# A mixing block and a mixture-of-experts block on one core: halves of the projection weights kept in scratch, a ring of seven places, another order of reading in the heads' sums

### What does this kernel compute?

```python
# first block, channel mix (its sums run beside the heads)
kc = square(relu(shift(xc) @ Wck))          # 512 -> 2048, "up"
vc = kc @ Wcv                               # 2048 -> 512, "down"
out1 = x2 + sigmoid(xc @ Wcr) * vc
# second block
attn = softmax(where(causal, q @ k.T * 32**-0.5, -inf))   # per head, 16 heads of 32
h = attn @ v
x = xn + h @ Wo.T                           # "proj"
out2 = x + moe(rmsnorm(x) * w_ln2)          # 8 experts, top 2, inner width 1024
out = x_in + out1 + out2
```

### What was edited?

The halves of the projection's weights are stored in scratch once, as those of up and down are, and loaded for the later sequences. After the last block that is split, the weights of the sums go through a ring of seven places of 128 x 2 x 512 (four old, three new), and each block's end loads the next four that are free. Within a sum the high halves of a and o are read in the first eight matmuls, and the low halves in the last four; before, each place's three matmuls stood together. The turn of the maxima moves from behind the first matmuls of step 4t+4 to the end of step 4t+3, on TensorE and on ScalarE. On SyncE the load of a head's slot is issued ahead of the loads of a step's later pieces.

```diff
--- before.py
+++ after.py
@@ -1515,9 +1515,23 @@
     sums_before = [k - ups_before[k] for k in range(PIECES + 1)]
     adds_before = [sum(o[0] == "proj" or o[0] == "down" and o[2] == CHUNKS - 1 for o in order[:k])
                    for k in range(PIECES + 1)]
-    split = [w for w in slices if w[0] == "proj" or w[1] == 0]
+    split = [w for w in slices if w[1] == 0]
     split_at = {w: n for n, w in enumerate(split)}
-    down_blocks = [o[0:3] for o in order if o[0] != "up" and o[3] == 0]
+    sum_blocks = [o[0:3] for o in order if o[0] != "up" and o[3] == 0]
+    kept_blocks = [o for o in sum_blocks if not o[1]]
+    in_place = [o for o in sum_blocks[:sum_blocks.index(kept_blocks[-1])] if o[1]]
+    ring_blocks = sum_blocks[sum_blocks.index(kept_blocks[-1]) + 1:]
+    assert len(in_place) == 1 and in_place[0][0] == "down"
+    PLACES = DEEP + RAW // 2
+
+    def place_of(block, q):
+
+        return (DEEP + ring_blocks.index(block) * DEEP + q) % PLACES if block in ring_blocks else q
+
+    loads = [(o, q) for o in in_place + ring_blocks for q in range(DEEP)]
+    load_turn = {}
+    for o, q in loads:
+        load_turn[o, q] = 1 + sum(place_of(*w) == place_of(o, q) for w in load_turn)
     proj_at = [order.index(("proj", b, 0, 0)) for b in range(B)]
     assert proj_at[B - 1] == pieces_before(STEPS)
 
@@ -1556,6 +1570,9 @@
             return ctx.enter_context(nc.semaphore("hd_" + name))
 
         buffers.lend(buffers.OVER_STREAMS, behind=streams.SLOTS * 2 * S)
+        with ExitStack() as lent:
+            lent.enter_context(nc.sbuf_tensor("hd_behind_halves", [P, streams.SLOTS * 2 * S], F32))
+            more_halves = lent.enter_context(nc.sbuf_tensor("hd_more_halves", [P, RAW // 2, 2, H], F32R))
         streams.tensors(nc, ctx, "hd_kept")
         qk, raw, x_hi, x_lo = streams.qk, streams.raw, streams.x_hi, streams.x_lo
         q2, k2 = qk[:, :, 0, :], qk[:, :, 1, :]
@@ -1586,6 +1603,10 @@
         buffers.lend(buffers.OVER_DOWNS)
         down = sb("down", [P, DEEP, 2, H], F32R)
         down_hi, down_lo = down[:, :, 0], down[:, :, 1]
+
+        def halves(place):
+            return down[:, place] if place < DEEP else more_halves[:, place - DEEP]
+
         acc = sb("acc", [P, TT, H])
         gate = sb("gate", [P, 2, H])
         buffers.lend(buffers.OVER_ROWS)
@@ -1636,7 +1657,7 @@
         up_kept = [sem(f"up_kept{m}") for m in range(DEEP)]
         down_kept = [sem(f"down_kept{m}") for m in range(DEEP)]
         up_in = [sem(f"up_in{m}") for m in range(DEEP)]
-        down_in = [sem(f"down_in{m}") for m in range(DEEP)]
+        down_in = [sem(f"down_in{n}") for n in range(PLACES)]
         relu_ready = sem("relu_ready")
         a_full = sem("a_full")
         a_hi_ready = sem("a_hi_ready")
@@ -1698,8 +1719,8 @@
                 if kind == "up":
                     sp.dma_start(d["up_halves"][c * DEEP + m],
                                  up[:, m].rearrange("p u k n -> p (u k n)").bitcast(F32)).then_inc(up_kept[m], 16)
-                if kind == "down":
-                    sp.dma_start(d["down_halves"][c * DEEP + m],
+                else:
+                    sp.dma_start(d["down_halves" if kind == "down" else "o_halves"][c * DEEP + m],
                                  down[:, m].rearrange("p u n -> p (u n)").bitcast(F32)).then_inc(down_kept[m], 16)
 
             def follow_split(n):
@@ -1718,16 +1739,31 @@
                     sp.dma_start(up[:, m].rearrange("p u k n -> p (u k n)").bitcast(F32),
                                  d["up_halves"][c * DEEP + m]).then_inc(up_in[m], 16)
 
+            def load_half(block, q):
+                kind, b, c = block
+                place = place_of(block, q)
+                sp.dma_start(halves(place).rearrange("p u n -> p (u n)").bitcast(F32),
+                             d["down_halves" if kind == "down" else "o_halves"][c * DEEP + q]).then_inc(down_in[place], 16)
+
             def load_next_downs(k):
-                at = down_blocks.index(order[k][0:3]) + 1
-                kind, b, c = down_blocks[at] if at < len(down_blocks) else ("none", 0, 0)
-                if kind == "down" and b:
+                block = order[k][0:3]
+                at = sum_blocks.index(block) + 1
+                if at < len(sum_blocks) and sum_blocks[at] in in_place:
                     sp.wait_ge(sum_done, sums_before[k] + 1)
-                    for m in range(DEEP):
-                        if b == 1 and c == 0:
-                            sp.wait_ge(down_kept[m], 16 * CHUNKS)
-                        sp.dma_start(down[:, m].rearrange("p u n -> p (u n)").bitcast(F32),
-                                     d["down_halves"][c * DEEP + m]).then_inc(down_in[m], 16)
+                    for q in range(DEEP):
+                        sp.wait_ge(down_kept[q], 16 * (kept_blocks.index(block) + 1))
+                        load_half(sum_blocks[at], q)
+                elif block == kept_blocks[-1]:
+                    sp.wait_ge(sum_done, sums_before[k] + 1)
+                    for q in range(DEEP):
+                        sp.wait_ge(down_kept[q], 16 * len(kept_blocks))
+                    for n in range(PLACES):
+                        load_half(ring_blocks[n // DEEP], n % DEEP)
+                elif block in ring_blocks:
+                    first = ring_blocks.index(block) * DEEP + PLACES
+                    sp.wait_ge(sum_done, sums_before[k] + 1)
+                    for n in range(first, min(first + DEEP, len(ring_blocks) * DEEP)):
+                        load_half(ring_blocks[n // DEEP], n % DEEP)
 
             def load_v(p):
                 b, half, c = pair_cols(p)
@@ -1770,11 +1806,14 @@
                     load_gate(*divmod(b * TT + m + 2, TT))
 
             for s in range(STEPS):
-                for k in pieces(s):
+                ks = pieces(s)
+                for k in ks[:1]:
                     follow(k)
                 if SLOTS <= s + 3 < N:
                     sp.wait_ge(turned_done, 3 * (s + 3 - SLOTS) + 3)
                     streams.load_slot(sp, s + 3)
+                for k in ks[1:]:
+                    follow(k)
                 if s % 2 == 0 and 2 <= s // 2 - 1 < N // 2:
                     sp.wait_ge(v_ready, s // 2 - 2)
                     load_v(s // 2 - 1)
@@ -1798,6 +1837,7 @@
                     experts.load_second(sp)
             sp.wait_ge(w_lo_ready, len(split))
             sp.wait_ge(up_done, ALL_UPS)
+            sp.wait_ge(sum_done, ALL_SUMS - DEEP)
             experts.sync(sp)
 
         @block.gpsimd
@@ -1900,7 +1940,7 @@
                     k = order.index((kind, b, c, 0))
                     if sums_before[k]:
                         act.wait_ge(sum_done, sums_before[k])
-                        act.wait_ge(down_kept[m], 16 * (c if kind == "down" else CHUNKS))
+                        act.wait_ge(down_kept[m], 16 * kept_blocks.index((kind, b, c)))
                     dst = down_hi[:, m, :]
                 act.activation(dst, raw[:, n % RAW, :], ACT.Copy).then_inc(w_hi_ready, 1)
 
@@ -2007,14 +2047,19 @@
                 if 0 <= i < N:
                     exps(i, 0)
                     exps(i, 1)
-                if s % SET == 0 and 0 < s <= N:
-                    max_row(s // SET - 1)
                 for k in ks[:1]:
                     begin(k)
                 if 0 <= i < N:
                     exps(i, 2)
                 for k in ks[:1]:
                     finish(k)
+                if i < 0 and s % SET == SET - 1:
+                    for k in ks[1:]:
+                        begin(k)
+                        finish(k)
+                    ks = ks[:1]
+                if s % SET == SET - 1 and s < N:
+                    max_row(s // SET)
                 if 1 <= i <= N and i % 2 == 0:
                     inverse_sums(i // 2 - 1)
                 if s % 2 == 0 and 0 <= s // 2 - 2 < N // 2:
@@ -2299,33 +2344,36 @@
                                x_lo[:, q, 1:S + 1], q == 0, q == HC - 1)
                 last.then_inc(up_done, 1)
 
-            def total(k, left_hi, left_lo, j, ready):
+            def total(k, left_hi, left_lo, ready_hi, ready_lo):
+                kind, b, c, j = order[k]
                 if k >= 2:
                     pe.wait_ge(*taken(k - 2))
                 cols = slice(j * P, (j + 1) * P)
+                bank = piece_bank(k)[:, :]
+                right = [halves(place_of((kind, b, c), q)) for q in range(DEEP)]
                 for q in range(DEEP):
                     if j == 0:
-                        ready(q)
-                    last = mm3(pe, piece_bank(k)[:, :], left_hi(q)[:, cols], left_lo(q)[:, cols], down_hi[:, q, :],
-                               down_lo[:, q, :], q == 0, q == DEEP - 1)
+                        if b == 0:
+                            pe.wait_ge(w_lo_ready, split_at[kind, b, c, q] + 1)
+                        else:
+                            pe.wait_ge(down_in[place_of((kind, b, c), q)], 16 * load_turn[(kind, b, c), q])
```

(44 more changed lines are left out.)

### Where does the old version spend its time?

The page is one execution under the profiler, slowest core; times in us unless marked ns, Lnnn a source line. Parts: engine busy times, 40 slices in busy tenths (PEclk is TensorE's granted clock), DMA queues, the critical chain, the costliest instruction groups (busy, mean ns, idle before and its releaser), DMA issues.

```text
span 1734.7 us, 26111 instructions
## 1 busy us (share of the span) xinstructions
PE 1623.8 (94%) x9014; PEld 1354.0 (78%) x9014; DVE 1021.1 (59%) x1980; ACT 916.6 (53%) x1649; POOL 482.7 (28%) x647
## 2 busy tenths in 40 slices
PE   3978899999989999999999899999999999999996
PEld 2756677877767777777768789898989898989895
DVE  6787743236665565565454655757565757575652
ACT  6465654334554655555643235656565656565652
POOL 4353420100211212211221312334342424252432
PEclk9989999999999999999999999999999999999998
DMA  6354576789897775984576565858585867676762
GB/s 233 107 166 153 206 221 174 231 257 317 244 284 188 208 209 141 267 234 125 160 228 213 211 192 192 284 199 270 199 276 200 271 220 251 236 242 227 246 229 25
DMA packets 119219, 370.12 MB, mean 213 GB/s; under 512 B 30175, under 2 KB 30175, under 8 KB 105378
## 3 DMA queue, kind: packets, MB, share of 16 engines
q1 hardware_dynamic: 98850, 329.36, 57.1%
q0 software_dynamic: 15696, 31.21, 9.8%
q10 hardware_dynamic: 4592, 8.52, 1.3%
HBM read 289.47 MB, written 85.72 MB: 216 GB/s over the span
## 4 chain that ended last, share of the span: by engine, by line
PE 66%; DVE 4%; DMA 3%; ACT 2%; issue 2%; SPq 1%; POOL 0%; DVEq 0%; ACTq 0%; POOLq 0%
PE bank L53 18%; PE bank L54 18%; PE bank L55 18%; PE bank L2283 4%; PE bank L2260 2%; PE bank L2248 2%; DMA st_qk<-hd_max_rows 1%; DVE ex_w_lo L2689 1%; PE bank L2792 1%; DMA st_qk<-scratch_qk 1%; DVE hd_a L2060 1%; DVE hd_down L2053 1%; PE bank L2352 1%; DMA scratch_rows_in<-hd_rows 1%; ACT ex_w_hi L2599 0%
## 5 line engine op out<-in xcount | busy, mean ns | idle before, releaser
L2689 DVE TENSOR_TENSOR ex_w_lo<-ex_stage,ex_w_hi 128x1024 fp32r<-128x1024 f32 x207 | 248.7, 1235 | 171.8 <-ACT ex_w_hi L2599 166.6
L2525 POOL TENSOR_TENSOR ex_a_lo<-ex_a,ex_a_hi 128x256 fp32r<-128x256 f32 x128 | 92.5, 745 | 293.2 <-ACT ex_a_hi L2621 293.1
L53 PE MATMUL bank<-ex_x_hi_a,ex_w_hi 128*128 128x256 f32 x512 | 144.8, 283 | 0.6 <-DVE ex_a L2727 0.6
L53 PE MATMUL bank<-ex_x_hi_b,ex_w_hi 128*128 128x256 f32 x512 | 144.6, 282 | 0.0
L55 PE MATMUL bank<-ex_x_hi_b,ex_w_lo 128*128 128x256 f32 x512 | 144.1, 281 | 0.0
L55 PE MATMUL bank<-ex_x_hi_a,ex_w_lo 128*128 128x256 f32 x512 | 144.1, 281 | 0.0
L54 PE MATMUL bank<-ex_x_lo_a,ex_w_hi 128*128 128x256 f32 x512 | 144.1, 281 | 0.0
L54 PE MATMUL bank<-ex_x_lo_b,ex_w_hi 128*128 128x256 f32 x512 | 144.0, 281 | 0.0
L2596 ACT ACTIVATE ex_w_hi<-ex_stage 128x1024 fp32r<-128x1024 f32 x134 | 133.8, 1048 | 1.2 <-DMA ex_stage<-in_w_moe 1.2
L2120 DVE CUSTOM_DVE_ANT_0 hd_masked<-bank,causal 128x512 bf16<-128x512 f32 (+3 forms) x256 | 114.6, 484 | 28.1 <-PE bank L2248 27.6
L53 PE MATMUL bank<-ex_w_hi,ex_a_hi 128*128 128x512 f32 x312 | 126.1, 404 | 0.3 <-DVE ex_w_lo L2689 0.3
(11 more groups left out here) (313 smaller groups left out, 4511.7 us busy)
## 6 DMA issues: line engine op xcount, KB each, us to landing
ex_stage<-in_w_moe SPq DMA_DIRECT2D x69, 1536.0 KB, 7.2
first_w<-in_w_moe SPq DMA_DIRECT2D x23, 1536.0 KB, 6.6
hd_up<-scratch_up_halves SPq DMA_DIRECT2D x48, 512.0 KB, 6.6
hd_down<-scratch_down_halves SPq DMA_DIRECT2D x48, 512.0 KB, 6.0
st_qk<-scratch_qk SPq DMA_DIRECT2D x64, 256.0 KB, 4.8
st_qk<-scratch_qk SPq DMA_DIRECT2D x128, 64.0 KB, 4.7
scratch_up_halves<-hd_up SPq DMA_DIRECT2D x16, 512.0 KB, 4.0
scratch_down_halves<-hd_down SPq DMA_DIRECT2D x16, 512.0 KB, 5.1
```

The costliest lines, as they stand in the source:

```text
L53: pe.matmul(out, lhsT=w_hi, rhs=x_hi, start=first, stop=False)
L2525: pool.tensor_tensor(a_lo[:, chunk.par, m, :], a[:, m, :], a_hi[:, chunk.par, m, :].bitcast(F32), ALU.subtract).then_inc(wide_lo_ready, 1)
L2689: return dve.tensor_tensor(dst, src, hi.bitcast(F32), ALU.subtract)
```

### How long did it take before?

| what | value |
|---|---|
| time, median of 3 | 1729.89 us |
| profiled execution, time | 1736.44 us |
| profiled execution, span | 1734.7 us |
| granted TensorE clock, mean | 0.981 |
| PE busy | 1623.8 us (94%) |
| DVE busy / ACT busy | 1021.1 us (59%) / 916.6 us (53%) |
| chain that ended last | PE 66%, DVE 4%, DMA 3%, ACT 2%, issue 2% |
| one matmul of the down-product (L53, L54, L55) | 412, 406, 404 ns |
| load of one place of down weights | 512 KB, 6.0 us to landing |
| one score matmul (L2248) / turned one (L2260), 290 to 980 us | 334 ns / 339 ns |
| split of one place, VectorE (L2053) / ScalarE (L1905) | 681 ns / 622 ns |
| low half of a, VectorE (L2099) | 691 ns |

### What happened to the run time?

New time over old: 0.9955, so close to no change.

| | before | after |
|---|---|---|
| time, median of 8 runs | 1729.74 us (1725.68 to 1730.82) | 1722.7 us (1719.1 to 1725.32) |
| ratio to before | | 0.9955, 95% interval 0.9941 to 0.9968 |
| profiled execution, span | 1734.7 us | 1719.3 us |
| granted TensorE clock, mean | 0.981 | 0.985 |
| first score matmul to last turned one | 378.2 to 887.4, 509.2 us | 376.7 to 870.6, 493.9 us |

A forecast was written before the change was run, and what follows sets the result against it. TensorE was taken to bound the heads' stage, so only its waits and lost clock could be won. Gains of 5 + 1.5 + 1.5 + 2 + 0.5 = 10.5 us, less 1 us for new waits, gave 9.5 us: 1720.5 us, range 1711 to 1729.

The forecast's parts named there:

- The bound: Heads' stage, 290 to 980 us: TensorE bounds it; only its waits, some 31 us, and clock lost behind them can be won.
- The projection's splits and the ring: Twelve splits (0.68 us) leave VectorE and as many ScalarE: 0.5 us gain; no gain from the ring.
- The maxima: Heads' stage: turned a step earlier, their DMA starts 2 to 3 us earlier, winning 5 of 6.3 us of TensorE waits.
- The slot and the clock: Heads' stage, full queues: earlier slot loads and fewer stops give back 1.5 us of wait and 2 us of clock.
- Low halves last: Sums: low half needed 0.8 us later, high half 1.2 us earlier; wins 1.5 of 5.2 us of waits.
- New waits: Waits the change adds, place not named: 1 us taken off the summed gain.
- The rival: Seven-place first fill delays slot loads, high halves bind at most down blocks, clock dips: costs 8 us, 1738 us; slower 0.07.

The follow-up runs named there:

- The mixed order: Kernel after without SyncE's last wait, sums reading three places' high halves, their low halves, then the fourth's high and low: 1714.59 us, 0.991 of before.

### Why was the prediction right on the time and wrong on its terms?

The prediction was 1720.5 us, 9.5 us below before, with a range of 1711 to 1729; measured were 1722.7 us, a ratio of 0.9955 (0.9941 to 0.9968), 7 to 8 us. The main cause of the gain is the one that it priced at 0.5 us; that the total came out near the measured time all the same is luck. Twelve splits of the projection's weights are gone from VectorE and ScalarE, and seven places let the stored halves be loaded ahead. With all other parts of the change but not these two, the kernel took 0.9977 of before (0.9966 to 0.9988); with them, and without the wait for the very last sum that the change adds on SyncE, 0.9927 (0.9899 to 0.9955). That is 0.0050, 8.6 us, more than the whole net result. Against it stands a loss of 5.0 us in one new wait, which nothing in the prediction named.

- **The bound: right.** It said that only TensorE's waits in the heads' stretch, and the clock behind them, can be won. The matmuls stayed at 9014, the stretch from the first score matmul to the last turned one fell from 509.2 to 493.9 us in the profiled pair (some 4 to 8 us of this is the long execution of before), and the expert stage from its second tile on stayed at 688 us.
- **The projection's splits and the ring, 0.5 us: mis-sized by a factor of more than ten.** The argument was that no load of down weights stood among TensorE's waits. That was true and beside the point: what stood there before were not loads but splits, three or four in a row on VectorE. The list of TensorE's waits hid them as "issue" (3.1 us) and as waits for the low half of o (1.5 us), which VectorE computes behind them. The chain of waits of the kernel before showed them as they are:

```profile
669.96 0.69 DVE hd_a L2060
670.65 1.97 DVE hd_down L2053 x4
...
673.58 0.79 DVE hd_o_lo L2140
```

  TensorE was busy 8.16 of the 10 us from 670 us there, and 9.89 of the 10 us from 660 us in the kernel after. The same chain has two more such entries, three splits at 810 us and four at 902 us, where TensorE was busy 8.81 and 7.22 us of ten. By the start times of the low halves of a, the kernel without kept halves and ring falls 6.7 us behind the one with them at these three projections, and 3.3 us more between 500 and 531 us. There no split of a later sequence is in the way; what goes away there are loads of the projection's unsplit weights on SyncE's queue, and whether they are the reason was not tested. Kept halves by themselves bring nothing: with them but four places the kernel took 1730.27 us, no better than before (1.0004), since 6.3 us of waits for the stored halves took the splits' place. Seven places with the projection still split for each sequence were not run; that TensorE had no wait for a stored down half in the kernel before speaks against a gain from them.
- **The maxima, 5 us of 6.3 us: mis-sized.** The waits vanished as said. But turning the maxima early in the kernel before brought 0.9 us (0.9995, not to be told from nothing), and turning them late again in the kernel after without SyncE's last wait cost 2 us. TensorE comes earlier to the next thing that is not there: with the maxima turned early alone, its waits for VectorE's row maxima were 7.0 us, against 5.7 us before and 4.8 us in another kernel with late maxima. The sum of a wait in the list is not what its removal brings.
- **The slot and the clock, 1.5 + 2 us: right in sum, with a condition.** Putting the old order of the slot loads back into the kernel after without SyncE's last wait brought a wait of 4.5 us and cost 3 us, wait and clock together. Alone on the kernel before, slot loads first brought nothing (1.0002): TensorE then waited 4.5 us for VectorE's row maxima, as VectorE was held 5.6 us by the load of the first block's gate in the same full queues. The three small parts together brought 4.0 us (0.9977, at least 2 us by its interval), though each alone brought under 1 us; since each of those is known to 2 to 3 us only, that they help each other is likely but not shown.
- **Low halves last, 1.5 us: wrong, it is nothing.** With it alone the kernel took 0.9999 of before, and with it taken back out of the kernel after without SyncE's last wait 0.993, beside 0.9927. The prediction had the right steps, the need of the last low half later by two matmuls and that of the last high half earlier by three, but it priced a matmul by its duration, 0.4 us, and so got 0.8 and 1.2 us. Matmuls overlap, and a sum moves on by the time from start to start (kernel before):

```profile
999.98 0.39 PE L53 MATMUL bank<-hd_down,hd_a_hi 128*128 128x512 f32 x1
1000.21 0.39 PE L54 MATMUL bank<-hd_down,hd_a_hi 128*128 128x512 f32 x1
```

  At 0.23 us each the high half is needed 0.7 us earlier, and it is ready 0.7 us before its low half: the wait can only change its name, and it did, from 5.2 us for the low half to 5.6 us for the high half, the longest 3.1 us in both. With the three low-half matmuls of the first places drawn ahead of the fourth place's high half, so that neither need moves forward, seven waits (6.2 us) became one of 2.4 us, 0.7 us less than the longest was, and the kernel took 0.991 of before.
- **New waits, 1 us: mis-sized, it is 5.0 us.** The code of the ring waits for the last sum of a block and then loads what is free, and does so behind the last block too, where nothing is left to load. SyncE's later loads stand behind that wait, so the experts' third and fourth weights went out at 1005.83 us, behind the very last sum, TensorE stood 4.0 us, and the clock fell to 0.66 in the window behind it. With the wait made conditional they went out at 1002.33 us, the stage was as long as before the change (56.1 us instead of 61.1), and the kernel took 1716.9 us (0.9927).
- **The rival, 1738 us: half right.** It feared that the high halves become the binding wait, and they did, but at the same size as the low halves before. It also feared that the first fill of seven places delays slot loads: with the slot loads first TensorE waits for no slot in any kernel with the ring, and with the old order only 0.3 us behind the fill.

So the sum came out near the truth because a gain priced 8 us too low met gains priced 5 us too high and a loss priced 4 us too low. That is luck, and not a sum that held. The measured parts, 0.0050 for ring and halves and 0.0023 for the three others together, less the 5.0 us that the wait takes, make 7.5 us, about the measured difference.

The Trainium skill ("Trainium Kernel Development and Optimization", section "Key Constraints") says that DMAs issued from SyncE's, ScalarE's and GpSimd's queues all run on the same 16 DMA engines and interleave. The traces fit this as far as they go: the maxima go out on ScalarE's queue, and in the kernel before one such transfer, of 8 KB, took 6.39 us from 711.39 us on, in a window with a DMA share of 1.06; no row shows one beside idle DMA engines. Within SyncE's own queue the order of issue decided who waited: near 505 us the windows show a DMA share of 1.0 to 1.1, and there a slot load took 12.36 us (4.7 us in the median) with the old order, and a gate load 12.09 us with the new one.

What stays open: the maxima's 2 us and the slot's 3 us come from differences of ratios whose intervals overlap; their waits in the traces (3.2 and 4.5 us) carry the reading, not the times. The 8.6 us of ring and halves are clear of noise, but their size is known to a few us only. The mixed order's advantage over the change's order, 0.0017, is likewise within the intervals.

### What carries over to other kernels?

Ask of a prefetch ring not only whether its loads are waited for today, but which work it lets you take off other engines: look in the chain of waits for short helpers that run several in a row just ahead of the engine that sets the end, since a list of waits may have them as "issue" or under the next instruction's name, as here. Check what the generic step of a ring does in its last turn: here a wait behind which nothing was left to load held back the next loads on the queue by 3.5 us and cost 5.0 us. Price a removed wait by the wait that comes next behind it. And count a shift in the order of matmuls by the time from start to start (0.23 us here), not by the duration of one (0.4 us).

### What did the runs show that was not expected?

Keeping the halves in memory without places to load them ahead was slower than splitting the projection's weights anew for each of the four sequences (1.0004 against 0.9977): the clock fell to 0.81 in the window from 665 us, where TensorE was busy 3.03 of 5 us. Part of what goes with the kept halves lies where none of the removed splits is: 3.3 us between 500 and 531 us. And delaying 2 MB of loads by two pieces cured the 3.4 us wait of VectorE that it was meant to cure, and the kernel took 12 us longer, with one stop of TensorE of 5.7 us.
